# A signal per column tile in all three norms, one wait ahead of the doubled maxima, one filler less

**Profiler page.** How to read it: one execution, slowest core, us unless ns; L and a number is a source line. 1 busy time by engine, 2 the same in 40 slices (tenths; PEclk the granted TensorE clock), 3 DMA queues, 4 the chain that set the end, 5 groups by cost and what they waited for, 6 DMA issues and landing times.

```text
span 130.3 us, 3187 instructions; the slowest of 8 cores (129.5 to 130.3 us)
## 1 busy us (share of the span) xinstructions
PE 123.7 (95%) x1346; PEld 89.7 (69%) x1346; DVE 61.0 (47%) x166; ACT 41.9 (32%) x97; POOL 8.2 (6%) x19
## 2 busy tenths in 40 slices
PE   5989999999999999999999999998999999999990
PEld 2366764767576855586788888778886788778860
DVE  5680257214636448787178876360536302230111
ACT  4030621264253140292455665271511020210110
POOL 0480000000001000100000000040002200000000
PEclk9999999999999999999999999999999999999999
DMA  4899980000499992397000000000000000001001
GB/s 106 182 268 233 240 213 1 0 0 5 97 345 233 269 230 46 66 249 229 12 0 5 0 5 0 5 0 5 0 0 0 5 0 3 0 0 44 5 0 44
DMA packets 5552, 10.24 MB, mean 79 GB/s; under 512 B 1116, under 2 KB 4514, under 8 KB 5154
## 3 DMA queue, kind: packets, MB, share of 16 engines
q1 hardware_dynamic: 5266, 9.88, 30.2%
q10 hardware_dynamic: 272, 0.15, 0.4%
HBM read 9.74 MB, written 0.29 MB: 77 GB/s over the span
## 4 chain that ended last, share of the span: by engine, by line
PE 52%; issue 35%; DVE 7%; DMA 2%; POOL 2%; DVEq 0%; POOLq 0%
PE ps L312 10%; PE ps L500 9%; PE ps L521 8%; PE ps L303 5%; PE ps L320 4%; PE ps L508 3%; DMA x<-in_x 2%; PE ps L374 2%; PE ps L280 2%; DVE mx L862 2%; PE ps L433 2%; PE ps L486 2%; PE ps L337 2%; DVE mx L874 1%; PE ps L383 1%
## 5 line engine op out<-in xcount | busy, mean ns | idle before, releaser
L736 ACT ACTIVATE probs<-ps 125x672 f32<-125x672 f32 (+2 forms) x28 | 18.9, 701 | 18.3 <-PE ps L402 10.4
L874 DVE TENSOR_REDUCE mx<-ps 112x1 f32<-112x375 f32 x40 | 19.6, 542 | 3.9 <-PE ps L383 3.8
L500 PEld LDWEIGHTS ps<-hT,w_s 128*128 128x128 f32 x128 | 17.6, 192 | 2.3 <-issue 1.1
L500 PE MATMUL ps<-hT,w_s 128*128 128x112 f32 (+1 forms) x128 | 18.7, 297 | 0.4 <-issue 0.4
L383 PE MATMUL ps<-k2T,q2T 32*112 32x375 f32 x80 | 15.3, 505 | 0.2 <-ACT q2T L710 0.2
L932 DVE SCALAR_TENSOR_TENSOR uT<-ps,b_s,gl 128x112 f32<-128x112 f32 (+1 forms) x16 | 5.0, 357 | 19.2 <-ACT gl L752 19.2
L752 ACT ACTIVATE gl<-ps,b_s 128x112 f32<-128x112 f32 (+1 forms) x16 | 5.2, 373 | 27.0 <-PE ps L508 27.0
L402 PE MATMUL ps<-q2T,k2T 32*125 32x112 f32 x240 | 13.7, 273 | 0.0
L402 PEld LDWEIGHTS ps<-q2T,k2T 32*125 32x125 f32 x240 | 13.0, 183 | 0.0
L521 PE MATMUL ps<-w_s,uT 128*112 128x320 f32 x40 | 12.2, 444 | 0.0
L1048 POOL TENSOR_TENSOR rstd<-var_eps,neghalf 112x1 f32<-112x1 f32 x6 | 3.5, 576 | 91.8 <-DVE var_eps L820 91.8
(11 more groups left out here) (92 smaller groups left out, 145.6 us busy)
## 6 DMA issues: line engine op xcount, KB each, us to landing
w_s<-in_w SPq DMA_DIRECT2D x1, 2560.0 KB, 13.3
w_s<-in_w SPq DMA_DIRECT2D x1, 1600.0 KB, 8.4
w_s<-in_w SPq DMA_DIRECT2D x2, 640.0 KB, 16.6
wkq_s<-in_wkq SPq DMA_DIRECT2D x2, 320.0 KB, 6.1
wvo_s<-in_wvo SPq DMA_DIRECT2D x1, 640.0 KB
wqo_s<-in_wqo SPq DMA_DIRECT2D x2, 320.0 KB
ctxT<-in_ctx_t SPq DMA_DIRECT2D x2, 187.5 KB, 6.2
wkv_s<-in_wkv SPq DMA_DIRECT2D x1, 320.0 KB, 8.1
```

Of the source, the lines that this page charges most:

```text
L500: pe.matmul(ps[:, psum.bank(use) + half, j * w:j * w + w], w1_s[:, kt, half * F + 128 * (2 * i + j):half * F + 128 * (2 * i + j) + 128], h ...
L736: psum.empty(act.activation(probs[0:keys, slot_of(name), 2 * half:2 * half + 2, 0:width], ps[0:keys, 2 * half:2 * half + 2, 0:width], ACT. ...
L874: psum.empty(dve.tensor_reduce(mx[:, maxima_of(f"tm1{k // 2}"), r, k % 2:k % 2 + 1], ps[0:N, psum.bank(use), 0:J], AX.X, ALU.max), use)
```

**Timings so far.**

| what | before |
|---|---|
| median of the runs | 132.12 us |
| profiled execution, its own time | 132.07 us |
| its span, slowest core | 130.3 us |
| TensorE matmul busy | 123.7 us (95%) |
| VectorE busy | 61.0 us (47%) |
| ScalarE busy | 41.9 us (32%) |
| fillers (L272) | 13, 5.8 us busy |
| feed-up weight loads (L500) idle until VectorE's columns | 0.5 us, once |

**Computes.**

```python
h1 = _ln(x, n1_g, n1_b)                                         # x: 16 x 112 x 320
x = _attn(h1, h1, q1, k1, v1, o1_w, o1_b, heads) + x
h2 = _ln(x, n2_g, n2_b)
x = _attn(h2, context, q2, k2, v2, o2_w, o2_b, heads) + x       # context: 16 x 375 x 192
h3 = _ln(x, n3_g, n3_b)
a, g = jnp.split(h3 @ ff_w1 + ff_b1, 2, axis=-1)
return a * jax.nn.gelu(g, approximate=False) @ ff_w2 + ff_b2 + x
```

**Change tried.**

- The first two column tiles of all three norms get a signal, and the projections behind them (keys and queries, cross queries, the feed-up of f00 and fd3) wait for it tile by tile.
- Ahead of a doubling VectorE waits only for the bank of the last reduction, which for the cross maxima is r=1 of the second group.
- Between the two transposes of the first norm stands one filler instead of two.
- VectorE clears the maxima behind the columns of member 1, and no longer ahead of them.

```diff
--- before.py
+++ after.py
@@ -286,6 +286,13 @@
                 def member(b):
                     return hT[:, :, b * N:b * N + N]
 
+                def wait_columns(n, b, kt):
+
+                    if kt < KT - 1:
+                        pe.wait_ge(columns_ready[b], (KT - 1) * n + kt + 1)
+                    else:
+                        psum.wait_emptied(pe, f"n{n}{b}")
+
                 def project_keys_queries(blocks):
 
                     for i in blocks:
@@ -293,10 +300,7 @@
                     for kt, r in enumerate(BIASED):
                         pe.wait_ge(wkq_loaded[kt], 16)
                         for b in MEMBERS:
-                            if kt < KT - 1:
-                                pe.wait_ge(columns_ready[b], kt + 1)
-                            else:
-                                psum.wait_emptied(pe, f"n0{b}")
+                            wait_columns(0, b, kt)
                         for i in blocks:
                             use = f"kq{i}"
                             for p, c, m in KQ_BLOCKS[i]:
@@ -479,15 +483,17 @@
                 def project_queries(b):
 
                     use = f"q{b}"
-                    psum.wait_emptied(pe, f"n1{b}")
                     psum.claim(pe, use)
                     for m in range(KT):
                         for kt, r in enumerate(BIASED):
+                            if m == 0:
+                                wait_columns(1, b, kt)
                             mm = pe.matmul(ps[:, psum.bank(use), m * N:m * N + N], wqo_s[0:r, kt, 128 * m:128 * m + 128],
                                            member(b)[0:r, kt], start=kt == 0, stop=kt == KT - 1)
                     psum.fill(mm, use)
 
-                def feed_up(use, parts=(0, 1)):
+                def feed_up(use, parts=(0, 1), fresh=None):
+
 
                     i, members = next((i, members) for name, i, members in FEEDS if name == use)
                     if 0 in parts:
@@ -496,11 +502,15 @@
                     w = len(members) * N
                     for j in parts:
                         for kt in range(2):
+                            if j == 0 and fresh is not None:
+                                wait_columns(2, fresh, kt)
                             for half in range(2):
                                 pe.matmul(ps[:, psum.bank(use) + half, j * w:j * w + w],
                                           w1_s[:, kt, half * F + 128 * (2 * i + j):half * F + 128 * (2 * i + j) + 128], hT[:, kt, c],
                                           start=kt == 0 and j == 0, stop=False)
                     if 1 in parts:
+                        if fresh is not None:
+                            wait_columns(2, fresh, KT - 1)
                         for j in range(2):
                             for half in range(2):
 
@@ -527,7 +537,7 @@
                 keep_busy(10)
                 pe.wait_ge(const_loaded, 32)
                 norm_turn(0, 0)
-                keep_busy(2)
+                keep_busy(1)
                 norm_turn(0, 1)
                 keep_busy(1)
                 pe.wait_ge(zero_row_set, 1)
@@ -636,8 +646,7 @@
                 norm_turn(2, 0)
                 cross_values(8)
                 pe.wait_ge(w1_loaded, 48)
-                psum.wait_emptied(pe, "n20")
-                feed_up("f00")
+                feed_up("f00", fresh=0)
                 psum.wait_emptied(pe, "pc8")
                 heads_turn(1, 1, 0)
                 cross_values(9)
@@ -653,8 +662,7 @@
                 feed_down(0, 0, first=True)
                 norm_turn(2, 1)
                 feed_down(0, 1)
-                psum.wait_emptied(pe, "n21")
-                feed_up("fd3")
+                feed_up("fd3", fresh=1)
                 feed_up("fd4")
                 feed_down(0, 2)
                 feed_down(0, 3)
@@ -678,7 +686,7 @@
                     for kt, r in enumerate(ROWS):
                         ins = act.activation(hT[0:r, kt, b * N:b * N + N], ps[0:r, psum.bank(use), kt * N:kt * N + N],
                                              ACT.Identity, scale=lnc[0:r, n, kt, 0:1], bias=lnc[0:r, n, kt, 1:2])
-                        if n == 0 and kt < KT - 1:
+                        if kt < KT - 1:
                             ins.then_inc(columns_ready[b], 1)
                     psum.empty(ins, use)
 
@@ -878,12 +886,12 @@
                         take_cross_maxima(k, r)
 
                 def double_cross_maxima(p):
-                    double_maxima(f"tm1{p}", 2, [f"x{k}r{r}" for k in (2 * p, 2 * p + 1) for r in range(4)])
+                    double_maxima(f"tm1{p}", 2, [f"x{k}r{r}" for k in (2 * p, 2 * p + 1) for r in (2, 3, 0, 1)])
 
                 def double_maxima(turn, groups, uses):
 
-                    for use in uses:
-                        psum.wait_emptied(dve, use)
+
+                    psum.wait_emptied(dve, uses[-1])
                     m = mx[:, maxima_of(turn)]
                     dve.tensor_copy(m[:, :, 8:8 + groups], m[:, :, 0:groups])                       .then_inc(doubled, 1)
 
@@ -961,9 +969,9 @@
                     norm_stats(0, b)
                 for b in MEMBERS:
                     norm_scale(0, b)
-                dve.memset(mx[:], 0.0).then_inc(maxima_cleared, 1)
                 dve.wait_ge(const_loaded, 32)
                 norm_columns(0, 1)
+                dve.memset(mx[:], 0.0).then_inc(maxima_cleared, 1)
                 make_masks()
                 take_keys(0)
                 take_keys(2)
```

**Predicted.** TensorE, busy 95% of the span, was taken as the bound, so only its idle stretches pay: 0.36 + 0.44 + 0.15 + 0.3 - 0.1 = 1.15 us, nearly all reaching the end, giving 130.95 us, range 130.3 to 131.7.

**Outcome.** Faster: a run takes 0.61% less time than it did.

The changed kernel takes 130.93 us (median of 20 runs, 130.58 to 132.79) against 132.12 us before; the ratio is 0.9939, 95% interval 0.9916 to 0.9962. The 20 runs fall into two groups. In 7 of them, one core, now this one and now that, shows a mean granted clock of 0.987 and a span about 2 us above the others; they took 132.25 to 132.79 us. One more, with a late core at full clock, took 131.90. The other 12 took 130.58 to 131.02 us, 130.76 in the median. A late core at full clock is no effect of the change: 9 of 49 executions of the kernel before, run beside the experiments, have one that ends more than 1 us behind the others. The profiled execution is one of the first group (132.51 us, core 5), so its page is that of the late core.

The account below looks back on a forecast made before the run.

Parts of the forecast that it names:

- Feed-up of member 0: Third norm: feed-forward of member 0 waits 0.44 us for all three column tiles; all of the 0.44 us should go.
- Feed-up of member 1: Third norm, member 1: about 0.15 us gained, since TensorE is still draining the feed-down there.
- Doubling of the maxima: Doublings held TensorE 0.4 us, a claim behind a cross reduction 0.3; fewer VectorE waits should return some 0.3 us.
- Cross queries: Second norm: no gain, as member 0's query bank still waits for the whole norm bank; more waits lose about 0.1 us.
- The start: First norm: one filler less lets member 1's transposes start earlier, ahead of the key and query projections; 0.36 us gained.
- Clearing the maxima later: Start, VectorE: the 0.48 us clearing would stand in the way of the earlier columns; behind them it has several us of room.
- The strongest way to a slower time: Start: the removed filler helps bring TensorE up to speed; half the projections at half rate add 3.4 us, about 134.4 us.

**Why the prediction of 130.95 us came close, and which of its terms did not.**

The change took the median from 132.12 to 130.93 us, and 130.95 had been predicted, with a range of 130.3 to 131.7. That the total fits so well is luck. The terms for the third norm, the doublings and the cross queries had been summed to 0.79 us, and the part of the kernel that they lie in became 1.42 us shorter; the 0.36 us foreseen for the start did not come; and executions in which one core's TensorE ran at half its clock for a while, named as a risk but left out of the sum, add 0.17 us to the median. These misses nearly cancel.

**Main cause.** From the first projection to the last addition an undisturbed core needs 117.42 us where it needed 118.84, that is 1.42 less. With the bank waits ahead of the feed-up put back the same part takes 118.19 us, and with VectorE's waits ahead of the doublings put back 118.03. So the column signals of the third norm are worth 0.77 us and the single wait of VectorE 0.61; together 1.38 of the 1.42.

**Feed-up of member 0: foreseen as 0.44 us, measured as 0.50.** The feed-up is the first projection of the feed-forward, and members 0 and 1 are a core's two batch rows. TensorE stood idle for the whole norm bank while its first column tile was ready; it now starts behind the first tile, and the stretch from the transposes to the feed-up fell from 1.64 to 1.14 us. Nothing later took it back.

**Feed-up of member 1: foreseen as 0.15 us, measured as 0.18.** A further 0.11 us came between there and the end and went when the bank waits were put back (24.92 against 25.03 us). It was not foreseen.

**Doubling of the maxima: foreseen as 0.3 us, measured as 0.61.** This is the mis-sized term. A doubling is a small copy of the row maxima on VectorE, behind which a turn (transposes) on TensorE waits. Ahead of each doubling VectorE had waited for every bank that its reductions had read, and now waits for the last alone. The prediction took the gain from the list of TensorE's waits, which had 0.4 us for two turns and 0.3 us for the claim of a bank. The first of these two turns brought nothing that lasted (the stretch ahead of it shrank from 10.51 to 10.44 us and the one behind it grew from 7.84 to 7.91), and the claim shrank by 0.09 us even with VectorE's waits put back. What paid was the first cross turn (6.29 to 5.99 us, and 6.28 with the waits back) and two places that the list leaves out: the first self-attention turn gained 0.09 us though no wait was listed for it, and the stretch of the later cross doublings 0.18 us (25.66 to 25.48, and 25.70 with the waits back) though TensorE read as busy there. The cost itself stood in VectorE's rows: ahead of a cross doubling it idled 0.33 us, and with one wait instead of eight no idle time is listed there, which makes about 0.33 / 7 = 0.05 us for each wait saved. "Perfetto Trace Analysis" of the Trainium skill, section "Identifying the Most-Contended Engine", says that matmul busy time is no good measure of how close a kernel is to its roofline; the trace agrees in so far as TensorE read as busy for 95% of the span before and after, while 1.42 us went.

**Cross queries: a loss of 0.1 us foreseen, none measured.** The stretch from the second norm to the first cross maxima, with the queries of member 0, is 5.69 us before and after: no gain, as foreseen, since the query bank still waits for the whole norm bank, and no cost that shows of the two added waits of TensorE. For member 1 the forecast of no gain failed on a small scale: its queries start 0.09 us earlier (7.62 to 7.53 us), also with VectorE's waits put back (7.53), so these do not give it; what does stays open. At the end the two experiments leave 0.04 us of the 1.42 for this and all else.

**The start: foreseen as 0.36 us, measured as little or nothing.** The step that failed is the assumption that one core's rows hold for all, and that earlier transposes reach the projections and the slowest core. The term was read from core 0, where the two fillers (multiplications of a constant tile, of no use but to keep TensorE at work) between the transposes took 0.94 us. Of the kernel before, a core that was held back and one that was not, core 4 and then core 5 (first statistics, transposes of member 0, the two fillers, transposes of member 1):

```profile
3.53 0.49 DVE L816 BATCH_NORM_STATS2 stats<-x 112x6 f32<-112x320 f32 x1 [0.54 <-DMA x<-in_x]
...
5.76 0.79 PE L280 MATMUL ps<-eye,z 112*128 112x112 f32 x3
...
6.34 1.06 PE L272 MATMUL ps<-warm 128*128 128x512 bf16 x2
...
7.20 0.60 PE L280 MATMUL ps<-eye,z 112*128 112x112 f32 x3
```

```profile
4.24 0.49 DVE L816 BATCH_NORM_STATS2 stats<-x 112x6 f32<-112x320 f32 x1 [1.26 <-DMA x<-in_x]
...
6.47 0.48 PE L280 MATMUL ps<-eye,z 112*128 112x112 f32 x3 [0.94 <-DVE z L828]
6.79 0.60 PE L272 MATMUL ps<-warm 128*128 128x512 bf16 x2
...
7.39 0.51 PE L280 MATMUL ps<-eye,z 112*128 112x112 f32 x3
```

On cores 0, 4, 6 and 7 the first transposes took 0.79 us where they take 0.48 on the others, and the two fillers 0.68 to 1.06 us instead of 0.60: TensorE was still slow there, though the granted clock reads 1.00. Only these four cores were held back. From the scaling of member 1's rows to its first column instruction they needed 1.37 to 1.86 us, and the other four 1.24 or 1.25; after, six cores need 1.24 or 1.25, one 1.34 and one 1.38. But the rows of the four held cores had come early (first statistics at 3.53 to 3.91 us), and two that were not held, cores 1 and 5, end as late as they do (130.2 and 130.3 us), because their first statistics start at 4.20 and 4.24 us. So the filler did not set the time of the slowest core in this execution.

Where the columns come earlier, the next wait can be for the weights: from the first statistics to the first projection the cores need 4.31 to 4.93 us before and 4.31 to 4.88 after. On three cores of the changed kernel the projections begin 0.78, 1.05 and 1.11 us after the first column instruction instead of 0.54; the last of them is core 3, where they wait for the load of `wkq_s`:

```profile
7.18 0.99 DVE L844 TENSOR_SCALAR hT<-ps,lnc 128x112 f32<-128x112 f32 x3 [0.68 <-PE ps L280]
...
8.29 6.76 PE L307 MATMUL ps<-hT,wkq_s 128*128 128x224 f32 x36 [1.01 <-DMA wkq_s<-in_wkq]
```

In whole times, on executions in which no core ended more than 1 us late, taking the filler from the kernel before, alone, gave 0.13 us (5 executions), and putting it back into the changed kernel cost 0.39 (8 executions, taken at another time than those of the changed kernel); why these two differ stays open. Clearing the maxima later shows no gain: in the kernel before with one filler less the clearing still stood ahead of the columns, which yet came 1.24 or 1.25 us after the scaling on five cores.

**The strongest way to a slower time came true in part.** The prediction named it: without the filler the projections run at half rate, plus 3.4 us if half of them do. It happened to one core in 7 of 20 executions, at about half of that price: in the profiled execution that core's projections took 8.39 us instead of 6.76, 1.63 us more. Since the slowest core is the metric, each of those executions took 132.25 to 132.79 us, above the 132.12 of before. The median of 20 shows only 0.17 us of it, as 12 of them were free of any core that ended late; their median is 130.76. That is luck too: with the bank waits of the third norm put back 6 of 12 executions had such a core, and the median went to 132.90 us, above the kernel before.

The stretches of core 5, the late one of the profiled execution, show it (columns: the stretch, its length, the busy time and count of TensorE, weight loads, VectorE, ScalarE and GpSimd, the granted clock, the DMA share, GB/s), with its projections below.

```profile
7.80:8.60 0.80, 0.41 (x4) 0.04 (x1) 0.48 (x2) 0.46 (x2) 0.74 (x2) 1.00 0.98 269
8.60:9.50 0.90, 0.84 (x3) 0.80 (x4) 0.84 (x3) 0.00 (x0) 0.79 (x3) 0.58 0.99 273
9.50:11.50 2.00, 2.00 (x7) 1.64 (x5) 1.01 (x8) 0.00 (x0) 0.40 (x2) 0.50 1.08 241
11.50:12.50 1.00, 1.00 (x6) 0.30 (x5) 0.00 (x0) 0.00 (x0) 0.00 (x0) 0.67 1.03 193
12.50:14.50 2.00, 2.00 (x14) 1.63 (x12) 0.00 (x0) 0.00 (x0) 0.00 (x0) 1.00 1.12 211
```

```profile
6.57 0.48 PE L280 MATMUL ps<-eye,z 112*128 112x112 f32 x3 [0.86 <-DVE z L836]
...
6.88 0.38 PE L272 MATMUL ps<-warm 128*128 128x512 bf16 x1
...
7.49 0.51 PE L280 MATMUL ps<-eye,z 112*128 112x112 f32 x3 [0.23 <-DVE z L836]
...
7.83 0.38 PE L272 MATMUL ps<-warm 128*128 128x512 bf16 x1
...
8.66 8.39 PE L307 MATMUL ps<-hT,wkq_s 128*128 128x224 f32 x36 [0.44 <-DVE hT L844]
```

Ahead of the fall the engine had paused 0.86, 0.23 and 0.44 us between small pieces of work; then the granted clock stood at 0.50, that is 1.2 of 2.4 GHz, for some 3 us of projections. The Trainium skill, "TensorE: Matmul & The Clock Gate", Part 1, says that the clock has these two levels and is gated by how busy TensorE has been of late; the trace agrees on the levels (0.50 and 1.00), and the counts that follow fit the rest.

That the missing filler makes the fall more frequent is shown by counting. A core dropped to 0.985 to 0.987 in 18 of 55 executions of four kernels with one filler between the transposes and one behind (the kernel before with nothing else changed is among them: 3 of 11), and in 1 of 49 of the kernel before, run beside the experiments, and 1 of 12 of the changed kernel with the filler back. With the filler set behind the second transposes, where TensorE waits for columns anyway, it was none of 11, the median 130.75 us and the ratio to before 0.989. Why a core falls in one execution and not in another is not settled: other cores of the profiled execution paused as well and kept their clock.

**What to carry to other kernels.**

Waiting tile by tile pays by about the idle time that the consumer shows (0.50 us for 0.44 here), if its output bank is not held by the same event; a semaphore wait that is already satisfied is not free on an engine whose results others wait for (0.61 us here), so one wait on the last of a run of in-order instructions should stand for all. A row read on one core is not the row of all: read a stage on every core, and on the one that ends last, before a term is taken from it. A filler that looks idle may be what keeps TensorE's clock up for the next stage: place it where the engine waits anyway, and judge the result by all cores of many executions, since one dropped core sets the time.

**What the runs showed of the hardware that was not expected.**

- Waits of VectorE for banks that were already emptied cost about 0.05 us each (0.33 us of idle time for eight in a row, none listed with one), while two more waits ahead of TensorE's matmuls for the cross queries cost nothing visible (5.69 us both times).
- One filler (0.38 us) less of TensorE's work between two pauses changes how often the clock falls: one core in about a third of the executions (18 of 55), against 2 of 61 with two fillers there and 0 of 11 with the second one moved.
- A mean granted clock of 1.00 does not say that the clock was up from the start, and one kind of late core at full clock is such a core. In the trace of the changed kernel with the filler back, core 3 reads 1.00 throughout and still has a span of 130.4 us against 128.5 to 128.9 on the others. Its rows show why: the two fillers behind the first transposes took 1.06 us and the one behind the second 0.63, where a single one takes 0.38 on the cores that are up, and the first 15 matmuls of its projections took 3.77 us (at 6.76 us for 36, 15 take some 2.8).

```profile
7.17 1.06 PE L272 MATMUL ps<-warm 128*128 128x512 bf16 x2
...
8.58 0.63 PE L272 MATMUL ps<-warm 128*128 128x512 bf16 x1
...
9.45 3.77 PE L307 MATMUL ps<-hT,wkq_s 128*128 128x224 f32 x15 [0.23 <-DVE hT L844]
```
